# Zeros of a scratch tensor issued ahead of SyncE's first row step

**Profile.** One profiled execution on the slowest core, in us unless ns is written; L12 is line 12 of the kernel. 1 busy time (PEld: TensorE's weight loads), 2 busy tenths in 40 slices (PEclk: granted clock), 3 DMA queues, 4 the chain that ended last, 5 costly groups with the idle time before them and its releaser, 6 DMA issues.

```text
span 2276.7 us, 42238 instructions
## 1 busy us (share of the span) xinstructions
PE 1858.7 (82%) x8979; PEld 1546.0 (68%) x8979; DVE 1031.1 (45%) x3863; ACT 1050.7 (46%) x3307; POOL 1601.1 (70%) x1659
## 2 busy tenths in 40 slices
PE   1688888888889777777799999999999999981048
PEld 1678778777888767767757777777777777660037
DVE  7766665566565666664800132231322222131347
ACT  6765666667666766304162333333333333330036
POOL 0777777777777777774577777777777777777370
PEclk7555555665655565555569999999999999995569
DMA  8933333333333333392622122221222222227376
GB/s 271 254 105 104 104 105 107 106 102 105 106 104 106 105 105 104 105 302 84 201 45 48 36 54 43 54 61 43 54 44 53 61 43 54 43 55 245 94 239 210
DMA packets 176660, 242.75 MB, mean 107 GB/s; under 512 B 48554, under 2 KB 133481, under 8 KB 176308
## 3 DMA queue, kind: packets, MB, share of 16 engines
q0 software_dynamic: 64912, 111.38, 20.3%
q1 hardware_dynamic: 99860, 90.86, 12.8%
q10 hardware_dynamic: 11664, 38.28, 4.3%
HBM read 166.83 MB, written 73.54 MB: 106 GB/s over the span
## 4 chain that ended last, share of the span: by engine, by line
POOL 53%; issue 19%; PE 13%; DMA 7%; ACT 3%; DVE 3%; SPq 2%; POOLq 0%; DVEq 0%; ACTq 0%
POOL grow L767 32%; POOL regC L741 19%; PE bank L1790 6%; DMA regC<-x_d,regE 4%; PE bank L1885 2%; PE bank L1727 2%; DMA srt_d<-srt 2%; POOL adst_d L752 2%; SPq L610 2%; ACT regA L802 1%; ACT ol L819 1%; ACT ohf L820 1%; PE bank L1883 1%; PE bank L1695 1%; PE bank L1754 1%
## 5 line engine op out<-in xcount | busy, mean ns | idle before, releaser
L741 POOL DMA_INDIRECT regC<-x_d,regE x771 | 757.2, 982 | 285.1 <-issue 219.1
L767 POOL DMA_INDIRECT grow<-node_d,srt x771 | 741.8, 962 | 235.1 <-issue 234.7
L1790 PE MATMUL bank<-regC 128*128 128x64 f32 x3084 | 661.5, 392 | 153.6 <-DMA regC<-x_d,regE 131.9
L1790 PEld LDWEIGHTS bank<-regC 128*128 128x128 f32 x3084 | 623.1, 301 | 185.7 <-DMA regC<-x_d,regE 154.0
L819 ACT ACTIVATE ol<-iof,sint 128x128 bf16<-128x128 f32 x1024 | 400.4, 391 | 48.2 <-PE bank L1695 48.1
L933 ACT ACTIVATE ol<-bank,b1s 128x256 f32<-128x256 f32 (+1 forms) x400 | 175.9, 472 | 488.4 <-PE bank L1848 457.0
L1847 PE MATMUL bank<-regC,ol 128*128 128x256 f32 x1568 | 385.1, 389 | 15.2 <-ACT ol L933 15.2
L1328 DVE TENSOR_TENSOR regB<-regB,bank 128x128 f32 x782 | 224.9, 288 | 369.5 <-PE bank L1790 347.1
L1837 PE MATMUL bank<-regB,regC 128*128 (+2 forms) x1600 | 377.0, 387 | 11.5 <-ACT ol L933 11.0
L1837 PEld LDWEIGHTS bank<-regB,regC 128*128 128x128 f32 x1600 | 293.8, 192 | 88.1 <-issue 33.7
L1847 PEld LDWEIGHTS bank<-regC,ol 128*128 128x128 f32 x1568 | 290.1, 191 | 90.6 <-issue 54.0
(11 more groups left out here) (343 smaller groups left out, 1549.6 us busy)
## 6 DMA issues: line engine op xcount, KB each, us to landing
grow<-node_d SPq DMA_DIRECT2D x1664, 0.1 KB
y_d<-regA ACTq DMA_DIRECT2D x49, 512.0 KB
grow<-x_d SPq DMA_DIRECT2D x1408, 1.0 KB
x_d<-regA SPq DMA_DIRECT2D x14, 896.0 KB, 4.1
regC<-x_d,regE POOLq DMA_INDIRECT x771, 3.3
grow<-node_d,srt POOLq DMA_INDIRECT x771, 2.4
sums_d<-zero SPq DMA_DIRECT2D x1, 12288.0 KB
sums_d<-regA ACTq DMA_DIRECT2D x32, 384.0 KB, 2.4
```

The costliest lines, as they stand in the source:

```text
L741: pool.indirect_dma_start(rows[:, i % RS, :], None, x1_d, bass.IndirectOffsetOnAxis(ap=step_src[:, k:k + 1], axis=0)).then_inc(landing(i)[ ...
L767: pool.indirect_dma_start(gslot(h)[:, t, :], None, node_d, bass.IndirectOffsetOnAxis(ap=srcu[:, h * HT + t:h * HT + t + 1], axis=0)).then_ ...
L1790: ins = pe.matmul(slot(k)[:, m * WN:(m + 1) * WN], given[:, m * P:(m + 1) * P], onehot[:, k % OS, :], start=True, stop=True)
```

**Timings so far.**

| what | value |
|---|---|
| time, median of 3 (lowest to highest) | 2274.07 us (2272.82 to 2276.15) |
| profiled execution: time, span | 2278.52 us, 2276.7 us |
| busy: TensorE, GpSimd | 1858.7 us (82%), 1601.1 us (70%) |
| busy: ScalarE, VectorE | 1050.7 us (46%), 1031.1 us (45%) |
| chain that ended last | GpSimd 53%, issue 19%, TensorE 13%, DMA 7% |
| DMA over the span | 242.75 MB, 107 GB/s |
| size of the zeros | 12288 KB in one transfer |

**Task.**

```python
# x (6250, 256); 100000 edges src, dst (sorted by dst); edge_index (2, 131072)
support = layernorm(x) @ hamilton(weight)
gnn = segment_sum(edge_weight[:, None] * support[src], dst, N)
x = x + tanh(batch_norm(gnn) * gamma + beta)
h = (layernorm(x) @ W_gat).reshape(M, HEADS, NUM_EXPERTS)
e = leaky_relu(a_src[src2] + a_dst[dst2]); alpha = softmax of e over the edges of one dst2
agg = segment_sum(h[src2] * alpha[:, :, None], dst2, M) + b_gat
gates = softmax(top2(layernorm(agg) averaged over heads))
x = x + sum over experts e of gates[e] * (gelu(layernorm(x) @ W1[e] + b1[e]) @ W2[e] + b2[e])
```

**Change tried.** The transfer that fills `sums_d` with zeros is issued by SyncE right after the reload of x and ahead of the first batch of single rows, instead of after the last batch and ahead of the store of the sorted keys. Its size, source, target and semaphore are the same.

```diff
@@ -586,6 +586,9 @@
                 sp.dma_start(xa[:, n0:n1, :], x[n0 * P:n1 * P, :].rearrange("(n p) d -> p n d", p=P)).then_inc(s_xr, 16)
             sp.dma_start(xa[0:LAST, NT - 1, :], x[(NT - 1) * P:N, :]).then_inc(s_xr, 16)
 
+            sp.dma_start(sums_d[0:E2, :].rearrange("(p t) w -> p (t w)", p=P).rearrange("p (q z) -> p q z", z=P),
+                         every(zero[:, 0:P], RUN * W // P)).then_inc(s_adz, 16)
+
             sp.wait_ge(s_idx, 1)
             at = [sp.alloc_register(f"row{i}") for i in range(HS)]
             for j, k in enumerate(BY_SP):
@@ -597,9 +600,6 @@
                     for i in range(HS):
                         node = sp.snap(at[i], min_val=0, max_val=N - 1)
                         sp.dma_start(spare[e0 + i:e0 + i + 1, :], x1_d[bass.ds(node, 1), :]).then_inc(s_sprow, 16)
-
-            sp.dma_start(sums_d[0:E2, :].rearrange("(p t) w -> p (t w)", p=P).rearrange("p (q z) -> p q z", z=P),
-                         every(zero[:, 0:P], RUN * W // P)).then_inc(s_adz, 16)
 
             sp.wait_ge(s_so, SORTED)
             sp.dma_start(srt_d.rearrange("(p t) w -> p (t w)", p=P), srt[AT_SORTED][:, :]).then_inc(s_srtd, 16)
```

**Effect.** New time over old: 1.0034, so close to no change.

| | time |
|---|---|
| before, median of 5 (lowest to highest) | 2276.07 us (2272.82 to 2277.32) |
| after, median of 5 | 2283.34 us (2279.86 to 2284.03) |
| ratio | 1.0034, 95% interval 1.0023 to 1.0045 |
| profiled executions, span | 2276.7 us before, 2281.3 us after |

The changed kernel is slower by about 7 us (5.2 to 10.2 us by the interval). The two traces stand 4.6 us apart, since the profiled execution of before, at 2278.52 us, lay above its median.

A forecast was written before the change was run, and what follows sets the result against it. It took GpSimd, without slack to win time back, to bound the kernel: 2274 + 17 (stall at the early place) + 1 (late second batch) - 13 (keys earlier) = 2279 us, range 2261 to 2288.

The forecast's parts named there:

- the likeliest of three: For the changed kernel's time: chances 0.25 faster by over 0.2%, 0.3 within 0.2%, 0.45 slower by over 0.2%.
- The hold and the first rows: First row step: zeros out at about 94 us, first row at about 147 instead of 95.32, TensorE stalled about 30 us.
- GpSimd's loss: Early row steps: 30 us stall plus 5 us for five TensorE steps, minus 18 us in 14 free slots: 17 us lost.
- a second batch that comes slightly late: SyncE's second batch of single rows after the early zeros: slightly late, 1 us added.
- The gain behind the sort: Sorted keys' store and reload: keys some 35 us earlier, but the end gains only about 13 us.
- The way to the other side: Single-row issues not held behind the zeros, leaving only the 13 us gain: 2261 us; chance of faster by over 0.2% is 0.25.
- No charge for traffic: GpSimd's gathers beside the early zeros: they keep their pace as before, so nothing is added.

**Why the prediction was right.**

The forecast was 2279 us, a range of 2261 to 2288, and slower as the likeliest of three. Measured were 2283.34 us against 2276.07 us. The mechanism was the one forecast: a loss at the early place that is larger than the gain at the late one. That the sizes came out so near is in part luck, as shown below.

**The main cause.** Moving the zeros ahead of SyncE's first batch of single rows holds that batch: its first transfer of 1 KB took 48.40 us, because it stands behind 12 MB of zeros on the same DMA queue. The batch was out at 213 us, where TensorE wanted it at 183.1 us; TensorE stood 31.20 us at step 96 (the first step whose rows SyncE fetches), and GpSimd, once its free slots were filled, stood 22.46 us. That cost is about 18 to 19 us, and the 13 to 14 us gained behind the sort do not make up for it. With the same zeros at the same time on ScalarE's queue the kernel took 2263.95 us, against 2276.66 us for the kernel before in those runs, with the same 365 GB/s and no such wait.

**The hold and the first rows.** The prediction read from the kernel before that a small issue behind the zeros is held until 47 us after theirs, let the zeros leave at 94 us, and put the first row at 147 us, the stall at 30 us. But 94 + 47 is 141, and nothing in it accounts for the other 6 us. Worked through from 141 us, its sum gives a stall of 24 us, a loss of 11 us and 2273 us, no slower than before. Measured: the zeros' issue began at 96.30 us and the first row's issue ended at 150.9 us (102.52 + 48.40), 54.6 us behind it, and the stall was 31.20 us. So the zeros left 2 us later and held 7 us longer than the working says, and the slip of 6 us happened to stand in for most of that. The longer hold belongs to this place: with the zeros at both places the early hold was again 54.9 us and the late one 48.1 us, and with the zeros issued behind the first batch it was 44.9 us. Early on, the reload of x was still moving: in the kernel before the DMA share was 1.09 from 90 to 100 us and 0.57 from 100 to 110 us, which by an estimate from the rates there (352, 175, then 105 GB/s) is some 6 us of transfer left at 96.30 us. That fits the 7 us; no run isolates it. In the Trainium skill's Perfetto Trace Analysis, section "DMA Instruction — HWDGE", the profiled time of a DMA instruction runs until all of its own descriptors have been generated, and the movement of its data is not in it. The second half agrees with this trace (3.63 us for 12 MB); why the 48.40 us stand in the row of the 1 KB transfer behind it, neither that section nor a run here says.

**GpSimd's loss.** The prediction took 30 us of stall, added 5 us until a group of slots comes free, and took off 18 us that 14 free slots cover: 17 us lost. Measured were 31.20 us of stall, 5.65 us until the next gather, and only 11 gathers from the start of the stall on (to 197.5 us), which cover 14.4 us: 31.20 + 5.65 - 14.4 is the wait of 22.46 us. The last row gather came only 18.2 us later. The rest was made good by small things: all gathers together were busy 753.6 us, where they were 757.2 us, and the first began 0.7 us earlier. So the 17 us were near the 18.2 us although the free slots were taken 4 us too high, since 4 us came back that the prediction, which gave GpSimd no slack to win anything back, did not count. With the zeros at both places the kernel's time rose by 0.85%, 19 us, which is this term by itself. The prediction added 1 us for a second batch that comes slightly late; TensorE waited for single rows only once in the whole trace, at step 96, so no wait stands behind that 1 us.

**The gain behind the sort.** The prediction did not count the 35 us by which the keys come earlier, only the 13.32 us that VectorE stood for them. The traces show 13.8 us won back between GpSimd's last row gather and its first node gather, and the kernel with the zeros on ScalarE's queue was 0.61%, 14 us, faster than before (10 to 18 us by the interval).

**The sum.** 19 - 14 = 5 us, by these two ratios; by the medians of the same runs it is 19.6 - 12.7 = 6.9 us. The two traces are 4.6 us apart, and the medians of the change itself 7.3 us, with an interval from 5.2 to 10.2 us. These agree within their scatter. The forecast of +5 us (2279 from 2274) lies at the lower edge of that interval.

**The way to the other side.** It was that single rows would not be held as the key store had been, giving 2261 us. The hold did happen. The figure was near for a kernel in which hardly any hold is left: with the zeros one batch later, where 13.9 us of hold remained and TensorE stood 3.8 us, the time was 2261.84 us.

**No charge for traffic.** The prediction added nothing for the gathers that run beside the zeros. GpSimd issued a gather every 1.25 us both with and without them: 40 from 100 to 150 us at 365 GB/s with the zeros on ScalarE's queue, and 40 at 119 GB/s in the kernel before.

**What to carry to other kernels.**

A large transfer that nobody waits for still delays every transfer issued behind it on its queue. Before moving one, list what follows it on that queue, when each of those is wanted, and how far the waiting engine and its buffers can run on: the cost is about what exceeds that slack. Here the same zeros cost 19 us ahead of rows that were 24 us early, with 14 us more in GpSimd's free slots, and 14 us ahead of the keys. On the other queue, one batch later, or in two halves the kernel took 2263.95, 2261.84 and 2262.92 us, near the 2261 us that were forecast for a kernel without the hold. And count the hold from what is on the queue at that place: it was 7 us longer behind the reload of x than where it had been read.

**What the runs showed of the hardware.**

A second queue kept small transfers clear of a large one. The Trainium skill's DMA: Bandwidth & Descriptors, section "Issuing engines are not separate DMA queues", says that starting DMAs on several engines only saves the sequencer's time to initiate them, usually small. In this case the time saved was on the sequencer, as that says, but it was not small: with the zeros on SyncE's own queue the first row alone took 48.40 us to issue, and with them on ScalarE's queue, draining at the same time, SyncE's 128 rows took 66.02 us together, against 64.91 us with no zeros there.

An issue row does not show its own cost. The zeros took 0.60 us to issue behind single rows, 3.63 us behind the reload of x, and the hold stood each time in the next transfer's row: 34.20 us for the key store before, 48.40 us for one row after, 25.9 us behind half of the bytes.
